# First attention of a fused block: three context chunks turned in one row through score banks, GpSimd's mask fill ahead of the units

### Which function is being tuned?

```python
Q = jnp.einsum('bsd,hdk->bhsk', query, Wq) + bq[None, :, None, :]
K = jnp.einsum('bsd,hdk->bhsk', key, Wk) + bk[None, :, None, :]
V = jnp.einsum('bsd,hdk->bhsk', value, Wv) + bv[None, :, None, :]
scores = jnp.einsum('bhqk,bhsk->bhqs', Q, K) * SCALE
scores = jnp.where(mask[:, None, :, :] == 0, MASK_FILL, scores)
soft = jax.nn.softmax(scores, axis=2)          # over the queries
out = jnp.einsum('bhqs,bhsv->bhqv', soft, V)
...
x = x + _L0_xattn_ref(_layernorm(x, axis=-1), ctx_1024, ctx_1024, mask, ...)
x = x + _L0_ffn_ref(_layernorm(x, axis=-1), ...)
x = x + _L1_xattn_ref(_layernorm(x, axis=-1), ctx_1024, ...)
x = x + _L1_ffn_ref(_layernorm(x, axis=-1), ...)
```

### What does the change do?

Context chunks 1, 2 and 3 of the first batch item are now all transposed in the lead-in, into score banks 0, 1 and 2, and ScalarE copies all three out ahead of the first exponential; before, only chunk 1 was (in bank 2), and chunks 2 and 3 were jobs of units 2 and 5. The value weights are turned and placed in the lead-in too. The key job of chunk 1 leaves the lead-in and becomes the job of unit 0. The other jobs are spread anew over units 0 to 10. GpSimd fills the eight mask pieces of chunks 2 and 3 in one row before its first unit, no longer one piece behind each of units 0 to 7. The warming matrix multiplies of the lead-in go from 14 and 4 to one stretch of 18.

```diff
--- before.py
+++ after.py
@@ -213,15 +213,15 @@
     K0_PLACED = tuple((c,) for c in range(len(K0_DIRECT), NC))
 
 
-    lead_in = [("ctxT", 0, 0), ("kd", 0, 0), ("q", 0, 0), ("k", 0, 1)]
+    lead_in = [("ctxT", 0, 0), ("kd", 0, 0), ("q", 0, 0)]
     at = {u: [] for u in range(UNITS)}
 
     def place(job, b, u):
         at[b * U + u].append(job)
 
-    for u, job in ((0, ("mask", 0, 1)), (1, ("v", 0, 0)), (2, ("ctxT", 0, 2)), (3, ("k", 0, 2)), (4, ("v", 0, 1)),
-                   (5, ("ctxT", 0, 3)), (6, ("mask", 0, 2)), (7, ("k", 0, 3)), (8, ("k", 0, 0)), (8, ("q", 0, 1)),
-                   (9, ("v", 0, 2)), (10, ("mask", 0, 3)), (11, ("v", 0, 3))):
+    for u, job in ((0, ("k", 0, 1)), (1, ("mask", 0, 1)), (1, ("v", 0, 0)), (3, ("k", 0, 2)), (4, ("v", 0, 1)),
+                   (5, ("mask", 0, 2)), (6, ("k", 0, 0)), (7, ("k", 0, 3)), (7, ("q", 0, 1)), (8, ("v", 0, 2)),
+                   (9, ("mask", 0, 3)), (10, ("v", 0, 3))):
         place(job, 0, u)
     for g in range(2, G):
         place(("q", 0, g), 0, NT * g - 6)
@@ -240,7 +240,7 @@
         place(("v1", t), 1, VALUES_FROM + VALUES_EVERY * t)
     order = lead_in + [j for u in range(UNITS) for j in at[u]] + [("y", B - 1)]
     def emptier(j):
-        return "act" if j[:2] == ("ctxT", 0) and j[2] > 1 else "kd" if j[0] == "kd" else "dve"
+        return "kd" if j[0] == "kd" else "dve"
 
     jobs = Jobs([(j, emptier(j)) for j in order], 2)
     q_jobs = [j for j in order if j[0] == "q"]
@@ -254,7 +254,6 @@
     FILL_PIECES = 4
     pool_fills = [(0, c, i) for c in range(2, NC) for i in range(FILL_PIECES)]
     dve_fills = [(0, 0), (0, 1)] + [(1, c) for c in range(NC)]
-    pool_fill_at = {n: x for n, x in enumerate(pool_fills)}
     dve_fill_at = {NT + 17 + 2 * c: (1, c) for c in range(NC)}
     CTX_DMAS = 2 if SK % P else 1
 
@@ -319,7 +318,7 @@
         score = [ps(f"score{i}", [P, HG // 2, SQ]) for i in range(SCORES)]
         w_stage = [x[0:H, :, :].rearrange("h a b -> h (a b)") for x in e[2:5]]
         mask_turned = score[SCORES - 1][:, :, :].rearrange("p h q -> p (h q)").bitcast(BF16)
-        ctx1_turned = score[2][:, :, :].rearrange("p h q -> p (h q)")
+        ctx_turned = [None] + [x[:, :, :].rearrange("p h q -> p (h q)") for x in score[0:NC - 1]]
         bias_turned = score[3][:, :, :].rearrange("p h q -> p (h q)")[:, 0:G + 2]
         attn_acc = ps("attn_acc", [P, 2, SQ])
         w_turned = [x[:, :, :].rearrange("p h q -> p (h q)")[:, 0:P] for x in (*score[0:2], attn_acc)]
@@ -357,10 +356,10 @@
         s_fill = {"dve": sem("fill_chunks_by_dve"), "pool": sem("fill_pieces_by_pool")}
         s_mask0 = sem("first_mask_chunk_turned")
         s_mask0_copied = sem("first_mask_chunk_copied")
-        s_ctx1 = sem("second_ctx_chunk_turned")
-        s_ctx1_copied = sem("second_ctx_chunk_copied")
+        s_ctx_turned = sem("first_ctx_rest_turned")
+        s_ctx_copied = sem("first_ctx_rest_copied")
         s_filled = sem("bank_filled")
-        s_emptied = {"dve": sem("bank_emptied_dve"), "act": sem("bank_emptied_act"), "kd": sem("k_direct_lo_ready")}
+        s_emptied = {"dve": sem("bank_emptied_dve"), "kd": sem("k_direct_lo_ready")}
         s_hi = {"act": sem("hi_part_ready_act"), "dve": sem("hi_part_ready_dve")}
         s_k0 = [sem(f"k_placed_group0_{n}") for n in range(len(K0_PLACED))]
         s_k = [sem(f"k_placed_group{g}") for g in range(G)]
@@ -395,8 +394,8 @@
                 wait_emptied(eng, ("mask", b, c))
 
         def wait_ctxT(eng, b, c):
-            if (b, c) == (0, 1):
-                eng.wait_ge(s_ctx1_copied, 1)
+            if b == 0 and c:
+                eng.wait_ge(s_ctx_copied, c)
             else:
                 wait_emptied(eng, ("ctxT", b, c))
 
@@ -476,7 +475,7 @@
                 place_k(0, 0, s0, r, s_k0[n], (1, 3))
                 if n == len(K0_PLACED) - 2:
 
-                    sp.wait_ge(s_filled, jobs.filled(("ctxT", 0, NC - 1)))
+                    sp.wait_ge(s_ctx_turned, NC - 1)
                     load_ctx(1)
                     load_ctx_rest(1)
             wait_emptied(sp, ("k", 0, 0))
@@ -658,12 +657,12 @@
                 src = w_in[:, 0, g * HG:(g + 1) * HG, :].rearrange("d h k -> d (h k)")
                 nc.gpsimd.tensor_scalar(wq_rows[:, g, :, :], src.unsqueeze(1).to_broadcast([D, CP, W]), 0.125, 1.0,
                                         ALU.mult, ALU.mult).then_inc(s_wq_rows, 1)
+            for piece in pool_fills:
+                fill_piece(*piece)
             pool.wait_ge(s_zero, SLOTS)
             for n in range(UNITS):
                 b, u = divmod(n, U)
                 scaled_v(n)
-                if n in pool_fill_at:
-                    fill_piece(*pool_fill_at[n])
                 for job in at[n + 1] if n + 1 < UNITS else []:
                     if job[0] == "q":
                         place_q(job)
@@ -824,7 +823,7 @@
             turn_biases()
             warm(6)
             ln.tensor(pe)
-            for j in lead_in[1:-1]:
+            for j in lead_in[1:]:
                 job(j)
             wait_filled_in(pe, 0, 0)
             for t in range(TB):
@@ -832,21 +831,22 @@
                     mm = nc.tensor.transpose(mask_turned[:, t * SQ + q * P:t * SQ + (q + 1) * P],
                                              fill[:, q, t * P:(t + 1) * P], sh.ident_bf[:, :])
             mm.then_inc(s_mask0, 1)
+            warm(18)
             pe.wait_ge(s_ctx, 16 * CTX_DMAS)
-            for t in range(TB, 2 * TB):
-                mm = nc.tensor.transpose(ctx1_turned[:, (t - TB) * P:(t - TB + 1) * P], ctx_rows[:, t, :], sh.ident[:, :])
-            mm.then_inc(s_ctx1, 1)
-            warm(14)
-            job(lead_in[-1])
-            warm(4)
-
             for i in range(2):
                 pe.wait_ge(s_w[i], 1)
+            for c in range(1, NC):
+                for t in range(TB * c, min(TB * c + TB, NT)):
+                    r = KT[t][1]
+                    mm = nc.tensor.transpose(ctx_turned[c][:, t % TB * P:t % TB * P + r], ctx_rows[0:r, t, :],
+                                             sh.ident[0:r, 0:r])
+                mm.then_inc(s_ctx_turned, 1)
+            turn_w(2)
+
             pe.wait_ge(s_b_cols, 1)
-            wait_ctxT(pe, 0, 1)
+            wait_ctxT(pe, 0, NC - 1)
             for n in range(AHEAD):
                 scores(n)
-            turn_w(2)
             for n in range(UNITS):
                 if n >= AHEAD:
                     scores(n)
@@ -917,27 +917,22 @@
                     bias, N = bias_of(j)
                     nc.scalar.activation(high_part(j), bank[jobs.bank(j)][:, 0:N], ACT.Identity,
                                          bias=bias).then_inc(s_hi["act"], 1)
-                elif jobs.emptied(j)[0] == "act":
-                    s0, r = CH[j[2]]
-                    act.wait_ge(s_filled, jobs.filled(j))
-                    nc.scalar.activation(ctxT[j[1]][:, s0:s0 + r], bank[jobs.bank(j)][:, 0:r],
-                                         ACT.Copy).then_inc(s_emptied["act"], 1)
 
             repeat_group0(wk_rows[:, :, :], 1, 1.0, s_wk_first)
             repeat_group0(wq_rows[:, 0, :, :], 0, 0.125, s_wq_first)
             place_w(1)
             place_w(0)
-            for j in lead_in[:-1]:
+            for j in lead_in:
                 empty(j)
             act.wait_ge(s_mask0, 1)
             nc.scalar.activation(fillT[:, 0:TB, :], mask_turned.rearrange("p (t q) -> p t q", q=SQ),
                                  ACT.Copy).then_inc(s_mask0_copied, 1)
-            act.wait_ge(s_ctx1, 1)
-            nc.scalar.activation(ctxT[0][:, BANK:2 * BANK], ctx1_turned, ACT.Copy).then_inc(s_ctx1_copied, 1)
-            empty(lead_in[-1])
+            for c in range(1, NC):
+                s0, r = CH[c]
+                act.wait_ge(s_ctx_turned, c)
+                nc.scalar.activation(ctxT[0][:, s0:s0 + r], ctx_turned[c][:, 0:r], ACT.Copy).then_inc(s_ctx_copied, 1)
+            place_w(2)
             for n in range(UNITS):
-                if n == 1:
-                    place_w(2)
                 for j in at[n - 1] if n else []:
                     empty(j)
                 r = KT[n % U % NT][1]
@@ -965,8 +960,6 @@
             ln.vector(dve)
 
             def empty(j):
-                if jobs.emptied(j)[0] == "act":
-                    return
                 bk_ = bank[jobs.bank(j)]
                 dve.wait_ge(s_filled, jobs.filled(j))
                 if j[0] == "ctxT":
@@ -1088,7 +1081,6 @@
             for j in (("q", 0, 0), ("kd", 0, 0)):
                 empty(j)
             fill_chunk(0, 1)
-            empty(("k", 0, 1))
             for n in range(AHEAD):
                 maximum(n)
             for n in range(UNITS):
```

### What did one profiled run look like?

One profiled execution on the slowest core, in us unless ns is written; L12 is line 12 of the kernel. 1 busy time (PEld: TensorE's weight loads), 2 busy tenths in 40 slices (PEclk: granted clock), 3 DMA queues, 4 the chain that ended last, 5 costly groups with the idle time before them and its releaser, 6 DMA issues. The chain is left out here.

```text
span 635.9 us, 15470 instructions; the slowest of 8 cores (631.5 to 635.9 us)
## 1 busy us (share of the span) xinstructions
PE 597.5 (94%) x5602; PEld 362.7 (57%) x5602; DVE 448.4 (71%) x1084; ACT 458.6 (72%) x1308; POOL 298.7 (47%) x445
## 2 busy tenths in 40 slices
PE   7779999999999989699999999999999999999877
PEld 5433322442233355267777777777777777768635
DVE  3769999788888856576667676765767666665356
ACT  3769999899999975467767676665576767667434
POOL 1332215145345500375655747476676767643224
PEclk9999999999999999899999999999999999999879
DMA  7037721000000000000000001000000000000000
GB/s 186 15 78 148 233 54 26 15 15 1 2 2 2 2 2 26 13 1 3 2 2 2 2 2 34 3 1 2 2 2 6 18 23 2 2 1 3 2 0 18
DMA packets 19571, 15.08 MB, mean 24 GB/s; under 512 B 8052, under 2 KB 17015, under 8 KB 19368
## 3 DMA queue, kind: packets, MB, share of 16 engines
q1 hardware_dynamic: 19496, 14.09, 8.9%
HBM read 10.67 MB, written 0.26 MB: 17 GB/s over the span
## 5 line engine op out<-in xcount | busy, mean ns | idle before, releaser
L951 ACT ACTIVATE a_e<-a_score,a_neg_max 128x256 f32<-128x256 f32 (+1 forms) x416 | 189.4, 610 | 12.5 <-DVE a_neg_max L1059 12.3
L1853 DVE TENSOR_SCALAR_CACHE_REDUCE a_e<-a_score,mask_fill 128x577 f32<-128x577 f32 (+1 forms) x128 | 131.7, 1047 | 46.9 <-PE a_score L1630 46.9
L1797 POOL TENSOR_SCALAR a_e<-a_e,a_recip 128x1601 f32<-128x1601 f32 x64 | 102.0, 1604 | 119.2 <-DVE a_recip L1865 119.2
L1059 DVE TENSOR_REDUCE a_neg_max<-a_score 128x2 f32<-128x512 f32 (+1 forms) x208 | 132.2, 676 | 28.7 <-PE a_score L781 28.3
L951 ACT ACTIVATION_READ_ACCUMULATOR a_e<-a_score,a_neg_max 128x1 f32 (+1 forms) x416 | 130.1, 343 | 0.0
L1696 ACT ACTIVATE a_eT<-a_bank 128x512 f32<-128x512 f32 (+1 forms) x160 | 77.5, 533 | 44.3 <-PE a_bank L1594 44.2
L1703 ACT ACTIVATE a_e<-a_e,a_least 128x1601 f32<-128x1601 f32 x64 | 103.5, 1621 | 1.5 <-DVE a_least L1860 1.5
L1594 PE MATMUL a_bank<-ident,a_e 128*128 128x128 f32 (+1 forms) x832 | 99.3, 276 | 2.8 <-POOL a_e L1797 2.8
L1607 PE MATMUL a_bank<-a_eT,v 128*64 128x128 f32 (+1 forms) x1664 | 98.0, 274 | 0.7 <-DVE a_eT L1829 0.7
L1607 PEld LDWEIGHTS a_bank<-a_eT,v 128*64 128x64 f32 (+1 forms) x1664 | 90.2, 137 | 13.8 <-issue 12.7
L1594 PEld LDWEIGHTS a_bank<-ident,a_e 128*128 128x128 f32 (+1 forms) x832 | 89.6, 140 | 7.0 <-issue 4.1
(11 more groups left out here) (258 smaller groups left out, 688.1 us busy)
## 6 DMA issues: line engine op xcount, KB each, us to landing
a_k_op<-a_k_parts SPq DMA_DIRECT2D x28, 100.1 KB, 2.2
a_mask_i<-in_mask_BxSxS_ik SPq DMA_DIRECT2D x3, 512.0 KB, 8.9
a_mask_i<-in_mask_BxSxS_ik SPq DMA_DIRECT2D x1, 1089.0 KB, 12.8
a_ctx_rows<-in_ctx SPq DMA_DIRECT2D x2, 512.0 KB
a_wkv_in<-in_L_xattn_Wkv SPq DMA_DIRECT2D x1, 1024.0 KB
a_mask_i<-in_mask_BxSxS_ik SPq DMA_DIRECT2D x1, 577.0 KB, 9.4
a_ctx_rows<-in_ctx SPq DMA_DIRECT2D x2, 256.0 KB, 5.1
a_wq_in<-in_L_xattn_Wq SPq DMA_DIRECT2D x1, 512.0 KB
```

The lines of the kernel that those rows point to most:

```text
L951: ex = nc.scalar.activation(e[n % SLOTS][0:r, i, :], score[w % SCORES][0:r, i % 2, :], ACT.Exp, bias=neg_max[n % SLOTS][0:r, i:i + 1], acc ...
L1059: nc.vector.tensor_reduce(neg_max[n % SLOTS][0:r, w % 2 * 2:w % 2 * 2 + 2], score[w % SCORES][0:r, :, :], AX.X, ALU.max, negate=True).then ...
L1797: nc.gpsimd.tensor_scalar(x, x, recip[u % SLOTS][:, 0:1], 1.0, ALU.mult, ALU.mult).then_inc(s_norm, 1)
L1853: nc.vector.tensor_scalar(e[u % SLOTS][:, w], taken(i, half), sh.mask_fill[:, b * QT + q:b * QT + q + 1], None, ALU.add, ALU.min, accum_ou ...
```

### How long did it take before?

| | |
|---|---|
| median of 3 runs | 636.38 us |
| the profiled execution | 637.67 us |
| its span on the slowest core (core 1) | 635.9 us |
| TensorE busy, share of the span | 597.5 us, 94% |
| ScalarE busy | 458.6 us, 72% |
| VectorE busy | 448.4 us, 71% |
| GpSimd busy | 298.7 us, 47% |
| exponentials of the first attention on ScalarE (line 951) | 416, 610 ns each, 189.4 us |
| idle time of ScalarE just before these | 12.5 us, 12.3 us of it ended by VectorE's maximum |

### What did the forecast say?

ScalarE was taken to pace the first attention past the first units, with early waits on VectorE's maxima before that. Gains of 1.3 + 0.4 + 1.5 = 3.2 us, taken as 3.0, gave 633.4 us, range 631.2 to 635.6 us.

### Did it help?

New time over old: 0.997, so close to no change.

The changed kernel takes 633.90 us (median of 5 runs, 633.49 to 635.79) against 636.38 us before (5 runs, 635.35 to 637.16). The ratio is 0.997, with a 95% interval of 0.9957 to 0.9983: about 1.9 us, or 0.3%, faster. The profiled execution of it took 635.79 us; its slowest core is core 5, with a span of 634.0 us. Here and in the experiments the ratios leave out executions in which the cores of one die ran longer at a lower clock, while the medians include them.

A forecast was written before the change was run, and what follows sets the result against it.

The forecast's parts named there:

- ScalarE paces past the first group, so what the first 13 units gain is kept: First attention: ScalarE busy 29.13 of 30 us from 60 to 90 us, so early gains last until the attention ends.
- Without the key job the first exponential comes 1.3 us earlier, counted as a gain: Lead-in: without chunk 1's key job before the first maximum, the first exponential comes near 19.1 us, not 20.39.
- 0.4 us net off ScalarE and 1.5 us back of its waits: Units: about 1.1 us of copies leave ScalarE, 0.69 us enters; about 1.5 of 8.1 us of waits comes back.
- The sum of 1.9 us that was forecast for the units: Early units: 0.4 us net of ScalarE work plus 1.5 us of its waits, apart from the lead-in's 1.3 us.
- 3.2 us added up: Whole change: 1.3 us from the lead-in, 0.4 us of ScalarE work and 1.5 us of waits; taken as 3.0.
- its 0.69 us on ScalarE: Units: ScalarE time of chunk 1's key job entering them, set against about 1.1 us of copies leaving.
- The other side: First value job delays unit 2: ScalarE waits 2 us more, lead-in gains nothing, 638.0 us; slower by over 0.2%: 0.07.

### Why the time was right and the sum behind it was not

The forecast was 633.4 us, and 633.9 us was measured, within the range of 631.2 to 635.6 us. The gain was put at 3.0 us; the ratio of 0.997 (0.9957 to 0.9983) makes it 1.9 us (1.1 to 2.7 us). The time came out, though its parts did not.

Two measures are used below. "Unit 0 to unit 13" is the time from ScalarE's first exponential of the first unit to that of unit 13, where the second group of heads starts. "At full clock" means on the cores whose granted TensorE clock stays at 1.00 in that stretch. The early jobs are TensorE's products for the context, mask, keys, queries and values of the first units; each fills one of two banks in turn and waits until the job two before it has been emptied. The key job is the product that makes the keys of the second context chunk (columns 512 to 1023), with the two steps that empty its bank.

**Main cause.** The gain comes from the units, not from the earlier first exponential. Two parts each make the kernel before faster when done alone: GpSimd's mask fill in one row (635.24 us, ratio 0.9981), since the mask job of chunk 2 no longer makes TensorE wait 1.6 us for a piece; and the context chunks and value weights in the lead-in (634.97 us, ratio 0.9979), since ScalarE and the two job banks are rid of them (unit 0 to unit 5 takes 9.6 us in place of 11.9 us). With both and the new places of the jobs, but the key job left in the lead-in, the kernel takes 632.31 us (ratio 0.9931): unit 0 to unit 13 takes 29.05 us at full clock, against 33.57 us before. The move of the key job and falls of TensorE's clock take back part of it. Of these 4.5 us the fill accounts for 1.6 us and the chunks for 2.3 us, as measured alone; about 0.6 us, an estimate by difference, is left for the new places of the other jobs, which no run isolates.

**ScalarE paces past the first group, so what the first 13 units gain is kept.** Right. Unit 13 begins 2.45 us earlier (median of the cores, 52.83 to 50.38 us), and from there to the end both kernels take about 580 us (578.9 to 581.9 before, 579.1 to 580.6 after).

**Without the key job the first exponential comes 1.3 us earlier, counted as a gain.** This is the step that failed. The first exponential does come 1.6 us earlier, but the work is only moved: the key's high part stands between ScalarE's units 0 and 1, and the first value job waits for the key's bank. The key job's move alone, in the kernel before, brought unit 0 forward by 1.8 us and made the way to unit 13 2.0 us longer: 637.38 us, ratio 1.0007, nothing gained. In the changed kernel the key job at unit 0 makes that way 2.8 us longer (31.84 against 29.05 us at full clock) for 1.6 us of earlier start, a loss of 1.2 us. The prediction had named the wait for the bank, but gave it no price of its own to set against the 1.3 us.

**0.4 us net off ScalarE and 1.5 us back of its waits.** The mechanism was right. At full clock the units gain 4.5 us without the key job in them (33.57 to 29.05 us) and 1.7 us with it (31.84 us). The sum of 1.9 us that was forecast for the units, with the key job in them, is near this 1.7 us. The mask fill counts for 1.64 us by itself, all in the step from unit 6 to unit 7.

**Not foreseen: the clock.** In the kernel before, seven of eight cores keep full clock from 18 to 60 us; in the changed one, three do. Unit 0 to unit 13 takes 33.1 to 35.7 us on the five cores with a fall against 31.84 to 31.91 us on the other three, which puts the median of all eight 1.3 us higher, and core 5 3.9 us. On core 5 TensorE waited 2.77 us for the bank ahead of the first value job, the granted clock then was 0.50, and the job took 2.08 us instead of 1.13. It was the only core whose clock fell there: its mask came late by DMA, while the others waited 1.58 to 1.75 us for the bank and kept the clock at that point. With short products in the waits all eight cores kept the clock and took 31.82 to 31.91 us. The time of that kernel, 633.79 us (ratio 0.9953, 0.9938 to 0.9968), is not clearly better than the 633.90 us of the changed one: on five of its cores the clock fell in the last stage instead, where about 10 us at the lower level go with some 2 us more.

So the sum is 4.5 us off in the units, 1.2 us back for the key job and 1.3 us back (median) for the clock: 2.0 us net, against 2.45 us between the medians at unit 13 and 1.9 us by the ratio of times. Taken in the prediction's own terms, the sum at full clock came out, 1.6 us of earlier start and 1.7 us in the units against 3.2 us added up. That was luck, as two errors cancel: the key job among the units costs 2.8 us, of which only its 0.69 us on ScalarE was priced by itself, and the rest of the change brings 4.5 us where 2.6 us (0.4 + 0.69 + 1.5) were counted. The clock's 1.3 us then stood in no term.

**The other side.** The case for 638.0 us was that the first value job's wait behind the key job costs ScalarE 2 us, that its later waits stay, and that the shorter lead-in gains nothing. The first half was right: the key job among the units costs 2.8 us. The later waits did not stay: unit 5 to unit 13 takes 19.5 us in place of 21.7 us at full clock. With the mask pieces put back behind the units they are back and longer: 641.87 us.

### What carries over to other kernels?

When work leaves a lead-in for the first units, follow it to the first point at which the engines run without a gap, and compare that point, not the first instruction of the stage. A job that waits in program order holds up all that stands behind it on its engine: with its input ready the mask job at unit 5 waits 0.2 us, and with the input made piece by piece it waits 3.75 us and the kernel with the same order of jobs takes 8.0 us more (641.87 against 633.90 us). And where TensorE waits between short bursts, look at the granted clock of every core: here its falls cost up to 3.9 us on one core, as the products behind the wait run at the lower level.

### What did the runs show of the hardware?

The granted clock was 1.00 or 0.50 of full speed in nearly every short window, with mixtures in between. At the lower level two score products of 512 columns start 0.43 us apart (23.83 and 24.26 us on core 5), at the higher one 0.22 us (25.36 and 25.58 us). The Trainium skill, page "TensorE: Matmul & The Clock Gate", section "Wait — 56ns, not 53.3ns?", gives 426.7 ns and 215.7 ns for the spacing of such products at 1.2 and 2.4 GHz, and this trace agrees.

The fall comes behind a wait: on core 5 TensorE was busy 0.04 of 2 us before it. The Trainium skill, page "TensorE: Matmul & The Clock Gate", section "Part 1: The HAM clock gate", says that the array's clock is gated down to 1.2 GHz when the engine has been idle; the runs agree, as filling the waits with products kept the clock at 1.00 on all cores. The same program need not fall on every core: ahead of the second query job of the changed kernel core 0 waited 1.75 us and its clock fell, core 3 waited 1.76 us and kept it. On core 4 of the kernel before, the clock fell behind a wait of 0.97 us.
